# A two-layer graph network: the extra tiles' products one step later on TensorE, their additions two steps later on VectorE

**Profiler page.** One profiled execution on the slowest core, in us unless ns is written; L12 is line 12 of the kernel. 1 busy time (PEld: TensorE's weight loads), 2 busy tenths in 40 slices (PEclk: granted clock), 3 DMA queues, 4 the chain that ended last, 5 costly groups with the idle time before them and its releaser, 6 DMA issues.

```text
span 1749.5 us, 25389 instructions
## 1 busy us (share of the span) xinstructions
PE 1332.8 (76%) x6200; PEld 975.3 (56%) x6200; DVE 1194.4 (68%) x3648; ACT 859.5 (49%) x2256; POOL 1064.2 (61%) x1168
## 2 busy tenths in 40 slices
PE   5699994775325776555666999976999999996774
PEld 1388881332113554555555666653777777775563
DVE  9799995596413333545667899983677777774776
ACT  0166760011101223444774777753666666663894
POOL 7777787777777776554110344447878787740344
PEclk8599995597557998766787999985999999997655
DMA  1010001132237886444455566631222222222785
GB/s 40 13 15 13 15 12 31 44 91 66 70 76 196 257 251 183 116 115 121 127 136 126 170 184 186 186 114 36 58 56 64 65 57 56 56 58 69 188 219 155
DMA packets 298498, 178.98 MB, mean 102 GB/s; under 512 B 28715, under 2 KB 290032, under 8 KB 298352
## 3 DMA queue, kind: packets, MB, share of 16 engines
q1 hardware_dynamic: 219712, 116.54, 25.2%
q0 software_dynamic: 29008, 36.18, 8.2%
q10 hardware_dynamic: 49632, 24.65, 4.9%
HBM read 111.18 MB, written 66.07 MB: 101 GB/s over the span
## 4 chain that ended last, share of the span: by engine, by line
PE 45%; POOL 27%; issue 16%; DVE 6%; ACT 3%; DVEq 2%; DMA 1%; SPq 0%; POOLq 0%; ACTq 0%
PE bank L1025 12%; POOL gat L511 12%; POOL lined L518 11%; PE bank L994 7%; PE bank L1018 7%; PE bank L956 5%; DVE res L1308 3%; PE bank L945 3%; PE bank L947 3%; PE bank L1034 3%; PE bank L987 2%; PE bank L1003 2%; POOL out L591 2%; ACT woh L689 2%; DVEq L1302 1%
## 5 line engine op out<-in xcount | busy, mean ns | idle before, releaser
L566 POOL DMA_INDIRECT gat<-x_d,src_i x196 | 253.2, 1292 | 59.1 <-issue 53.2
L528 POOL DMA_INDIRECT placed<-pay,pos_i x196 | 191.7, 978 | 106.4 <-issue 106.4
L511 POOL DMA_INDIRECT gat<-in_x,key_i x196 | 207.0, 1056 | 64.7 <-issue 62.4
L1308 DVE TENSOR_TENSOR res<-res,bank 128x128 f32 x588 | 168.5, 287 | 108.5 <-issue 21.6
L518 POOL DMA_INDIRECT lined<-in_x,other_i x196 | 195.6, 998 | 59.7 <-issue 59.7
L956 PE MATMUL bank<-woh,pw 128*128 128x128 f32 x784 | 153.0, 367 | 103.6 <-ACT woh L694 69.1
L1025 PE MATMUL bank<-prod,ident 128*128 128x280 f32 x896 | 217.5, 401 | 0.0
L956 PEld LDWEIGHTS bank<-woh,pw 128*128 128x128 f32 x784 | 136.7, 267 | 121.2 <-issue 78.3
L1025 PEld LDWEIGHTS bank<-prod,ident 128*128 128x128 f32 x896 | 171.2, 191 | 46.7 <-issue 0.6
L56 ACT ACTIVATE xt<-bank 128x128 f32<-128x128 f32 x98 | 26.9, 275 | 334.3 <-PE bank L897 327.3
L1018 PE MATMUL bank<-rw,ht 65*128 65x384 f32 x392 | 141.3, 513 | 23.5 <-ACT ht L738 14.0
(11 more groups left out here) (204 smaller groups left out, 2843.6 us busy)
## 6 DMA issues: line engine op xcount, KB each, us to landing
pw<-placed SPq DMA_DIRECT2D x588, 68.0 KB, 2.1
pw<-placed SPq DMA_DIRECT2D x98, 272.0 KB
xin<-in_x_t SPq DMA_DIRECT2D x53, 256.0 KB
placed<-pay SPq DMA_DIRECT2D x49, 272.0 KB, 2.4
x_d<-res POOLq DMA_DIRECT2D x49, 256.0 KB, 3.8
placed<-pay SPq DMA_DIRECT2D x28, 448.0 KB, 3.2
out<-out ACTq DMA_DIRECT2D x49, 256.0 KB, 2.7
xin<-in_x_t ACTq DMA_DIRECT2D x45, 256.0 KB
```

The costliest lines, as they stand in the source:

```text
L511: pool.indirect_dma_start(gat[:, t, :], None, x, bass.IndirectOffsetOnAxis(ap=key_i[:, 0, t:t + 1], axis=0)).then_inc(s_gat, 16)
L528: pool.indirect_dma_start(placed[1].rearrange("t p r -> (t p) r"), bass.IndirectOffsetOnAxis(ap=pos_i[:, 1, t:t + 1], axis=0), pay[i % 4][ ...
L566: pool.indirect_dma_start(gat1[g % 3][:, k, :], None, x1_d, bass.IndirectOffsetOnAxis(ap=src_i[:, t:t + 1], axis=0)).then_inc(c_gat[g % 3] ...
L1308: add.up(dve.tensor_tensor(into, into, quarter(bank + k // G, k % G), ALU.add))
```

**Starting point.**

| what | value |
|---|---|
| median of three runs | 1751.95 us (1747.58 to 1753.8) |
| profiled execution, its own time | 1751.27 us |
| its span in the trace | 1749.5 us |
| TensorE busy | 1332.8 us, 76% |
| VectorE busy | 1194.4 us, 68% |
| ScalarE busy | 859.5 us, 49% |
| GpSimd busy | 1064.2 us, 61% |
| mean granted TensorE clock | 0.833 |
| GpSimd's 196 scatters (L528) | first at 528.5 us, last at 825.3 us; 969 ns median, 106.4 us idle ahead of them |

**Reference program.**

```python
# 100,000 nodes of 32 features, 25,000 edges sorted by dst; layer 0 of two:
ex1 = e * x[src]
ex2 = e * x[dst]
mi = jnp.zeros_like(x).at[dst].add(ex1)
mo = jnp.zeros_like(x).at[src].add(ex2)
h = jnp.concatenate([mi, mo, x], axis=1)
h = jnp.tanh(h @ W1 + b1)
h = jnp.tanh(h @ W2 + b2)
h = jnp.tanh(h @ W3 + b3)
h = jnp.tanh(h @ W4 + b4)
x = _layernorm(x + h)
...
# layer 1 computes a message per edge from x[src], adds it at dst, and normalizes again
```

**Patch.** TensorE's loop walks in step q the extra groups of step q - 1, whose one-hots were made in the step before, and VectorE's loop adds in step q the products of the groups of step q - 2. VectorE's and ScalarE's making of the one-hots stays in step q. The loop gets one step more, and the wait for the first tiles' results (`s_res`) now stands in front of group 0. Work, buffers and instructions of each group are the same.

```diff
-        WALKED = EXTRA_FROM + -(-NG // EXTRAS) + 1
+        WALKED = EXTRA_FROM + -(-NG // EXTRAS) + 2
...
                 for b in first_steps(q):
                     walk_first(b)
-                if extra_steps(q):
-                    pe.wait_ge(s_res, NB)
-                for g in extra_steps(q):
+                for g in extra_steps(q - 1):
+                    if g == 0:
+                        pe.wait_ge(s_res, NB)
                     walk_extra(S_EXTRA + g)
...
                 for g in extra_steps(q):
                     hot_extra(S_EXTRA + g, 0)
-                for g in extra_steps(q - 1) if q else ():
+                for g in extra_steps(q - 2):
                     if g == 0:
                         dve.wait_ge(s_res, NB)
                     add_extra(S_EXTRA + g, 0)
```

**After the run.** The edit saved 2.6% of the run time.

The changed kernel takes 1708.62 us (median of four runs, 1702.32 to 1708.92) against 1752.69 us (median of four) for the kernel before: 44.1 us less, a ratio of 0.9737 with a 95% interval of 0.9713 to 0.9762. The profiled execution took 1708.92 us, its span is 1707.1 us.

The account below looks back on a forecast made before the run. The prediction took 20 steps to be bound by a loop through three engines, not by one engine; cutting it saves 20 x (7.26 - 5.3) = 39 us, less about 4 us of drain, giving 1717 us, range 1706 to 1735.

Parts of the forecast that it names:

- The mechanism: Steps q 27 to 46 beside the scatters: a loop through TensorE, VectorE and ScalarE sets 7.26 us a step; the change cuts it.
- The step's new length: Loop beside the scatters: a step falls from 7.26 to 5.3 us with handshakes, saving 39 us over 20 steps.
- VectorE's work: Per step of the changed loop: 4.1 us for two groups, 0.69 us payload and two small offset subtractions, some 5.1 us.
- handshakes: Per step of the changed loop: allowance included in the 5.3 us taken, above engine work of some 5.1 us.
- GpSimd's four scatters: Per step of the loop: four scatters of 0.97 us with 0.30 us between them, 5.1 us needed.
- The drain: End of the loop: one added step with only eight VectorE additions before order 1's one-hots gives back about 4 us.
- The other side: Row buffers freed a step later make loads the wait: step stays 7.3 us, drain adds 4 us, 1756 us; held unlikely.
- The sum: Whole kernel: 39 us saved in the loop less about 4 us of drain, 35 us reaching the end, 1717 us.

**Why the prediction was right, and which of its terms was off.**

The change moves TensorE's 16 products of a step one step later and VectorE's additions two steps later, in the loop that runs beside the scatters of GpSimd. A step stands for one payload to the next. Forecast were 1717 us (range 1706 to 1735) from 1752 us; measured were 1708.6 us.

**The mechanism held, and it is the main cause.** The prediction read from the chain of waits that the step before was a loop through three engines: VectorE's payload and offsets, ScalarE's one-hots, TensorE's 16 products, TensorE's projection of the next group, and again the payload. TensorE took its instructions in the order of its stream, so the projection stood behind products that waited for one-hots made in the same step. VectorE waited for the projection in all 20 steps, 54.8 us together; after the change in two, 4.9 us. The step fell from 7.28 to 4.61 us in the mean of 19, and the loop by 50.7 us. With TensorE's products alone moved the step is 4.68 us and the kernel took 1703.1 us (ratio 0.9713, 0.9677 to 0.9748); with the additions alone moved it is 7.20 us, and the kernel took 1751.3 us, as before. One product more in each group lengthened the kernel before by 13.8 us and left the changed one at its ratio (0.9738 for 0.9737), though there TensorE's clock rose with it, so that its busy time stayed the same. That the products no longer bound the step is seen in single steps: with TensorE's products alone moved, steps with 3.65 and with 2.02 us of products took 4.58 and 4.60 us. The Trainium skill says in "Trainium Architecture — The Big Picture", section "Inside one NeuronCore", that each engine has its own instruction stream and that they meet only through semaphores; the trace agrees, since with the order in TensorE's stream alone changed, and the same instructions, VectorE's waits for the projection fell from 54.8 to 2.3 us.

**The step's new length was mis-sized: 5.3 us forecast, 4.61 us measured in the mean, 4.83 us from the third payload on.** Four things made it.

- VectorE's work was taken as 4.1 us for the one-hots and additions of two groups, from the later stage that walks order 1's extra tiles, plus 0.69 us of payload and 0.3 us of offsets, 5.1 us. In the changed loop the whole round is 4.57 us where nothing holds it up: from start to start, 0.60 us for the payload, 0.14 us for the offsets and 3.83 us for the one-hots and additions. In that later stage two groups also take only 3.86 us where nothing waits (881.02 to 884.88 us, kernel before); the mean pace of 4.1 us holds waits, 1.2 us for TensorE and 0.8 us that the profile leaves open in those 30 us.
- 0.2 us was added for handshakes; the timeline of that round of 4.57 us shows no such time.
- GpSimd's four scatters, 5.1 us a step, were taken as a floor of the step. Over these 20 steps they were not: the four payload buffers let VectorE run ahead. From the third payload to 724.6 us a step takes 4.57 to 4.94 us; the steps from 724.6 to 774.0 us take 4.95 us on average (49.47 over 10), and there the waits for scatters that have to land show (2.8 us in five steps). The last scatter starts 17.7 us behind the last payload (791.7 against 774.0 us), where it was 5.3 us before. Behind the last payload, five more steps of the loop keep VectorE until the last offsets at 794.9 us. The DMA queue that loads order 1's rows, which need all scatters landed, did wait 6.8 us for them, where it had not in the kernel before; but VectorE made order 1's first one-hots at 804.4 us, right behind its own additions. So the scatters are now close to setting the end, and do not yet.
- The start was not in the sum. VectorE has no additions in the first two steps of the changed loop, and they take 5.5 us together where they took 14.9. The other 17 steps gave 41.5 us of the 50.8 us from first to last payload, these two 9.4 us.

With the payload made twice in the changed kernel, 0.7 us more for VectorE in each step, the step grew from 4.62 us (the changed kernel on the same chip) to 5.24 us and the loop by 11 to 12 us in the trace, while the scatters took 259.8 us for 258.9. VectorE is what sets the loop now. The times of that run, 1717.9 us against 1710.6 us, scatter too much to show it by themselves.

**The drain was sized well.** Some 4 us were to be given back by the loop's added step, for eight additions more. VectorE went from the last offsets of order 0 to the first one-hot of order 1 in 6.1 us before and in 9.6 us after, with the additions alone moved in 9.6 us, and with the products alone moved in 5.9 us: 3.5 us for the eight additions. The stretch from the last offsets to the stage of matrices grew from 112.5 to 115.7 us, 3.2 us; with the additions alone moved it was 116.6 us, and with the products alone moved, which needs no added step, 111.2 us. That stretch repeats less well: a second profiled execution of the changed kernel has 113.2 us.

**The other side did not come.** Row buffers that are freed a step later could have made the loads the wait. No wait for a row load shows among the waits of the changed loop, though the core's DMA moved 178 GB/s there for 117 before.

**The sum.** Forecast were 39 - 4 = 35 us; the trace has 50.7 - 3.2 = 47.5 us in the changed stretch, and the medians of the runs 44.1 us. The profiled pair differs by 42.4 us, as its changed execution came to the loop 4.9 us later, by an earlier stage that the change does not touch.

**What to carry to other kernels.**

Where a chain of waits visits several engines in turn and none is busy all the time, look for the instruction that only stands in the wrong place of a stream: here the next projection stood behind products that waited for the same step's one-hots, and making those products one step later, when their one-hots were ready, was worth the 44 us without one instruction less. Delay only the engine that cuts the loop; the further delay on VectorE brought nothing that could be measured and put eight additions, 3.5 us, behind the loop. The pace of an engine that takes over from a ring of buffers, as GpSimd with 5.1 us of scatters a step here, is no floor while the ring can hold what it is behind; here it was 17.7 us behind at the end. An engine's own work per step is read from start to start in a stretch in which it waits for no other.

**What the runs showed of the hardware that was not expected.**

TensorE's granted clock in the loop rose from 0.66 of full speed to 0.83 with the same number of products. Before, TensorE waited for ScalarE's one-hots ahead of the products of every step, 57.1 us over 18 steps; after, it stood idle 23.6 us ahead of them over 17. At the lower level (1.2 GHz, granted 0.50) the 16 instructions took 3.75 us, at the higher (2.4 GHz, granted 1.00) 2.02 us. With one product more per group the changed kernel's loop had 0.93 of the clock, and the kernel before 0.69 for 0.66. The Trainium skill ("TensorE: Matmul & The Clock Gate", section "Part 1: The HAM clock gate") says that the throttled state is the default and that activity lifts it; the trace agrees in that both kernels were granted more when they had more products.

One product more in each group, two in a step, cost the kernel before 0.62 us a step and not the 0.94 us of two products at the lower level. TensorE's busy time there grew by just this, from 73.82 us (342 instructions) to 85.15 us (414) over 18 steps, 0.63 us each; at the old mean of 0.216 us an instruction it would have grown by 0.86 us, an estimate. In the changed kernel steps of 4.57 to 4.71 us hold products of 3.57 us as well as of 2.02 us, so the higher clock goes with the gain and does not make it.

The start of the first scatter, ahead of all that was changed, lay between 527.3 and 535.3 us over the profiled executions. The gathers before it (L511) took 1056 ns each in the trace of the kernel before and 1077 ns in that of after, 4.1 us over 196 of them, which is nearly the 4.5 us between the two starts.
